# Causal attention over keys: the diagonal blocks taken last instead of first, and the key pieces loaded in rising order

## The edit

In `phase_2b` each pair now takes its key blocks in rising order, so that the four masked blocks come last, where they came first. The key pieces are issued in rising order too, where the last one came first. With 4 blocks (the first query chunk) and one piece (chunks 0 to 3) the two orders agree. The number of instructions and bytes does not change.

```diff
             def issue_k_loads(pr):
-                pcs = [npiece - 1] + list(range(npiece - 1))
-                for pc in pcs:
+                for pc in range(npiece):
                     sl = kg[0] % 3
...
-                order = list(range(max(0, kcnt - 4), kcnt)) + \
-                        list(range(0, max(0, kcnt - 4)))
+                order = list(range(kcnt))
```

## What the kernel has to compute

```python
q = jnp.einsum('bsd,hde->bhse', x, Wq)
k = jnp.einsum('bsd,hde->bhse', x, Wk)
v = jnp.einsum('bsd,hde->bhse', x, Wv)
scores = jnp.einsum('bhse,bhte->bhst', q, k)
causal = jnp.tril(jnp.ones((S, S), dtype=bool))
scores = jnp.where(causal, scores / jnp.sqrt(jnp.float32(E)), jnp.float32(-jnp.inf))
attn = jax.nn.softmax(scores, axis=-1)
out = jnp.einsum('bhst,bhte->bhse', attn, v)
```

## Baseline

| | us |
|---|---|
| median of 2 runs (5529.97 to 5564.94) | 5547.46 |
| profiled execution | 5547.04 |
| span of its slowest core (core 2) | 5545.5 |
| TensorE busy | 3424.4 (62%) |
| ScalarE busy | 1953.1 (35%) |
| VectorE busy | 1719.6 (31%) |
| GpSimd busy | 639.0 (12%) |
| mean granted TensorE clock, cores 0 to 3 and 4 to 7 | 0.761, 0.769 |
| 2825 to 2895 us (first query chunk), granted clock | 0.50 |
| 4500 to 5000 us, granted clock | 0.77 |
| 4500 to 5000 us, TensorE, ScalarE busy | 352.2, 286.0 |

### Its profile

The page is one execution under the profiler, slowest core; times in us unless marked ns, Lnnn a source line. Parts: engine busy times, 40 slices in busy tenths (PEclk is TensorE's granted clock), DMA queues, the critical chain, the costliest instruction groups (busy, mean ns, idle before and its releaser), DMA issues.

```text
span 5545.5 us, 45696 instructions; the slowest of 8 cores (5481.5 to 5545.5 us)
## 1 busy us (share of the span) xinstructions
PE 3424.4 (62%) x14217; PEld 1288.1 (23%) x14380; DVE 1719.6 (31%) x3093; ACT 1953.1 (35%) x2677; POOL 639.0 (12%) x952
## 2 busy tenths in 40 slices
PE   1157776556677756666655556666666767767772
PEld 1022222234445432222211111111111111111111
DVE  3122121243321223233213443333333232232226
ACT  0012222222222212222233434454564646647660
POOL 2100000000000000010022222121211101101100
PEclk9968778767788768888865666667777778778775
DMA  7633232211100012333210010100001110110100
GB/s 200 175 99 114 93 116 103 76 57 39 56 29 31 35 70 101 116 111 109 103 53 28 24 39 26 40 33 30 29 23 43 34 43 21 36 41 17 40 13 30
DMA packets 195295, 343.27 MB, mean 62 GB/s; under 512 B 64179, under 2 KB 93875, under 8 KB 195062
## 3 DMA queue, kind: packets, MB, share of 16 engines
q1 hardware_dynamic: 166886, 251.19, 13.8%
q0 software_dynamic: 28176, 89.15, 5.0%
HBM read 260.60 MB, written 75.50 MB: 61 GB/s over the span
## 4 chain that ended last, share of the span: by engine, by line
PE 33%; ACT 19%; DVE 18%; DMA 13%; issue 11%; POOL 4%; DVEq 1%; SPq 0%; ACTq 0%; POOLq 0%
ACT arena_b L1264 9%; PE pc L723 5%; PE psQ L1069 4%; ACT k_sb L1264 4%; DMA q_scr<-arena_b 4%; PE pc L1233 4%; PE psQ L683 3%; POOL arena_b L1273 3%; PE pc L1059 3%; DVE stat L810 2%; PE psQ L1257 2%; DMA k_scr<-arena_b 2%; PE psQ L1309 2%; PE psQ L1314 2%; DVE arena_b L807 1%
## 5 line engine op out<-in xcount | busy, mean ns | idle before, releaser
L1264 ACT ACTIVATE arena_b<-psQ,negC 128x1024 bf16<-128x1024 f32 x792 | 862.7, 1150 | 545.1 <-PE psQ L1257 494.1
L683 PE MATMUL psQ<-arena_b 128*128 128x512 bf16 x2000 | 588.5, 448 | 272.3 <-ACT arena_b L699 169.2
L1233 PE MATMUL pc<-arena_b,v_sb 128*65 128x512 bf16 x1584 | 563.5, 442 | 138.2 <-POOL arena_b L1273 119.2
L1257 PE MATMUL psQ<-arena_b 64*128 64x512 bf16 x1536 | 353.1, 451 | 297.6 <-ACT arena_b L1264 199.3
L1320 DVE COPY arena_f<-psQ 64x512 f32<-64x512 f32 x64 | 43.7, 682 | 1381.2 <-PE psQ L1309 1381.2
L1264 ACT ACTIVATE k_sb<-psQ,negC 128x1024 bf16<-128x1024 f32 x360 | 415.0, 1153 | 36.9 <-PE psQ L1257 36.2
L1273 POOL TENSOR_SCALAR_AFFINE_SELECT arena_b<-arena_b 128x512 bf16<-128x512 bf16 x384 | 298.2, 805 | 584.5 <-ACT arena_b L1264 584.5
L683 PEld LDWEIGHTS psQ<-arena_b 128*128 128x128 bf16 x2048 | 209.1, 110 | 604.6 <-issue 494.8
L1069 PE MATMUL psQ<-arena_b,k_sb 128*128 128x256 bf16 x2176 | 320.1, 298 | 7.1 <-DMA arena_f<-x 7.1
L723 PE MATMUL pc<-arena_b 128*128 128x512 bf16 x1000 | 260.1, 424 | 104.0 <-DMA arena_b<-wvT_s 51.6
L531 DVE TENSOR_REDUCE nmax<-psQ 1x1 f32<-1x512 f32 x144 | 97.7, 679 | 630.9 <-PE psQ L664 346.2
(11 more groups left out here) (178 smaller groups left out, 4094.9 us busy)
## 6 DMA issues: line engine op xcount, KB each, us to landing
arena_f<-x SPq DMA_DIRECT2D x64, 512.0 KB, 6.1
arena_f<-xs SPq DMA_DIRECT2D x64, 512.0 KB, 4.5
arena_b<-wkT_s SPq DMA_DIRECT2D x16, 1024.0 KB, 7.6
arena_b<-wqT_s SPq DMA_DIRECT2D x16, 1024.0 KB, 6.8
arena_b<-wvT_s SPq DMA_DIRECT2D x16, 1024.0 KB, 7.4
q_scr<-arena_b POOLq DMA_DIRECT2D x128, 128.0 KB, 2.2
xs<-arena_f POOLq DMA_DIRECT2D x32, 512.0 KB, 3.4
arena_b<-wkB_s SPq DMA_DIRECT2D x16, 1024.0 KB, 7.3
```

The source lines that it names most:

```text
L683: p.op("tensor", lambda e_, b=bank, ws=wslot, dc=dc, ec=ec: e_.matmul(b.ap()[:, :], wbuf[:, ws, dc % 4, ec * 128:(ec + 1) * 128], lnxT[:, ...
L1233: p.op("tensor", lambda e_, hh=hh, kc=kc, h=h, att=att, pos=pos, kcnt=kcnt: e_.matmul(pb[4 + hh].ap()[0:65, :], v_sbB[:, kc, h, :], att, s ...
L1257: p.op("tensor", lambda e_, b=bank, hh=hh, ks=kslots[ksl], koff=koff, pr=pr: e_.matmul(b.ap()[:, :], ks[hh * 64:(hh + 1) * 64, koff:koff + ...
L1264: p.op("scalar", lambda e_, ap=AP2[pos % 3], half=half: e_.activation(ap[:, :, :], psQ.ap()[:, half * 1024:(half + 1) * 1024], AF.Exp, bia ...
```

## On the chip

The edit hardly moved the run time (-0.38%).

| | before | after |
|---|---|---|
| median | 5522.22 us (42 runs) | 5503.18 us (43 runs) |
| profiled execution | 5547.04 us | 5496.4 us |
| span of the slowest core | 5545.5 us | 5494.9 us |
| first exponential of attention B to the end, mean of 8 cores | 2718.7 us | 2694.1 us |

The ratio of the time after to the time before is 0.9962, 95% interval 0.9945 to 0.9979. Against 5522 us that is 21 us less, between 12 and 30 us. The medians hold some runs in which one die ran at a lower clock, which this ratio and those of the experiments leave out. "Before" here has its median from 42 runs, where the prediction started from 5547 us of two. The two profiled spans differ by 51 us, but attention B accounts for 24.5 us only, in the mean of the cores; the rest lies ahead of it, where the program is the same.

The account below looks back on a forecast made before the run. Prediction: a pair's middle is bound by ScalarE's exponentials, its first blocks by TensorE waiting for GpSimd's masks, its end by a serial chain. Sum: 5547 - 116 + 120 + 15 = 5566 us, range 5510 to 5625 us.

Parts of the forecast that it names:

- within 2%: Whole kernel: time after the change within 2% of the time before, chance 0.92; faster by over 2% 0.03, slower 0.05.
- The masks leave the head of 56 pairs: Head of 56 of 64 pairs: TensorE waits 133.0 us for masks there; seven eighths, 116 us, goes away.
- The masks' mean of 805 ns should improve in the tail: Masks at the head average 805 ns; in the tail, with VectorE mostly done, they should get shorter; 620 ns in one pair.
- The masks come back in the tail: Tail of 56 pairs: last block's mask adds 1.24 us, backlog and wake-ups 0.9 us; some 2.15 us a pair, 120 us.
- The broadcast of the sums falls more often into the low clock: End of a pair: stalled TensorE may more often run the sums' broadcast at 1.93 instead of 1.04 us; 15 us charged.
- The key pieces hide either way: Loading of the key pieces: hidden in either order, nothing in the sum.
- The rival to slower: Tail stalls drop the clock in every pair, both broadcasts take about 0.9 us more; 5708 us, slower by over 2%, chance 0.05.
- the first term: Head of 56 pairs: 116 us of TensorE's waits for masks goes away.
- the two terms at the end of a pair: Tail and closing chain of 56 pairs: returning masks cost 120 us, low-clock broadcasts of the sums 15 us.

## Review

### Why the prediction was wrong

The prediction was 5566 us, slightly slower (19 us more than 5547); the kernel became 21 us faster (ratio 0.9962, interval 0.9945 to 0.9979), at 5503 us. The class "within 2%" was right, the direction and the range were not. Of the 63 us between 5566 and 5503 us, 25 us is the starting level: 5547 us came from two runs, the median of 42 is 5522 us. From 5522 us the same sum gives 5541 us, and the range, moved down by as much, would have held 5503 us; the direction would still have been wrong.

**The main cause of the outcome.** The change moves GpSimd's masks from the first blocks of each pair of heads to the last ones. Before it, the masks of pairs 1 and 5 of each query chunk ran beside VectorE's layer-norm passes, which read two tensors in SBUF. A mask took 1.40 us there and 0.60 to 0.66 us in all other pairs. With the diagonal blocks last the masks come after these passes (but for the chunk with 8 blocks, where they still took 0.98 us): 0.66 us a mask on average, and the two pairs went from 44.48 to 39.37 us and from 43.98 to 39.37 us, 68 us over 14 pairs. In pairs 2, 3, 4, 6 and 7 the change is a loss, 44 us in all.

Three runs show it directly. With the new order in pairs 1 and 5 alone the kernel took 0.9841 of the time before, and attention B was 68.5 us shorter in the traces, against 24.5 us with the full change. With the three two-source passes on each tile replaced by row sums, which take as long (1.22 us, against 1.23 us for an undisturbed two-source pass) but read one tensor and write one column, the old order took 0.9846 of the time before, and attention B was 95 us shorter. With this replacement in both kernels the new order was 1.25% slower than the old one, 67 us in the traces. So the change by itself is a loss of 67 us, and the end of a collision that cost 95 us turned it into a gain; some 4 us of the collision stay, in the chunk with 8 blocks. Whether the collision comes from what the passes read or from what they write was not separated by a run.

**Step by step.** The times by stage are worked out from the starts of the exponentials and the starts and ends of the value products in both traces, chunks 1 to 7, mean over the cores, summed over the 56 pairs. The head runs from a pair's first exponential to its fifth, the middle from there to the fourth from the end, the tail from there to the end of the last value product, and the closing chain from there to VectorE's last scaling.

- *The masks leave the head of 56 pairs and give back seven eighths of TensorE's 133 us of waits, 116 us.* This is the term that failed. Head and middle together became 152 us shorter (90.5 and 61.3 us): 99 us of it in the 14 pairs with the collision (7.1 us each), 53 us in the other 42 (1.3 us each). The prediction priced a wait at its own length. TensorE's idle time in this stretch did fall by 110 us, close to the 116 us, but its busy time for the same number of blocks fell by 41 us as well. A starved TensorE had stayed at the low clock: in the chunks with 16 blocks or more, pairs 1 and 5 took 17.0 us from the first exponential to the ninth at a granted clock of 0.50, and 10.5 us at 0.64 with the row sums. The row sums took 69 us out of TensorE's waits for masks (132.5 to 63.9 us, mean of the cores) and 95 us out of the pairs. That 80 of these 132.5 us lay in the 14 pairs did not change the sum, but it hid on what the sign hung.
- *The masks' mean of 805 ns should improve in the tail.* The row was read and the direction right (616 ns after), but it got no price in the sum. A mean of 805 ns over a smallest value of 602 and a median of 612 ns, which the trace also had, says that some masks take far longer; looking for those would have led to the 14 pairs.
- *The masks come back in the tail with 2.15 us a pair, 120 us.* Right in mechanism, 15 us too large: the tails grew by 104.7 us, 1.87 us a pair. The last value product starts 1.45 us after the end of the last exponential in the median, where it started 0.14 us after it.
- *The broadcast of the sums falls more often into the low clock, 15 us.* Right in direction, too small: the closing chains grew by 25.5 us, and the granted clock in them, in the chunks with 16 blocks or more, fell from 0.71 to 0.62 on average.
- *The key pieces hide either way.* Right: their order alone gave 1.0005, interval 0.9990 to 1.0020.
- *The rival to slower, the stalls in the tail drop the clock and both broadcasts are slow in every pair, 5708 us,* did not come: in the chunks with 16 blocks or more the tail had a granted clock of 0.95 to 1.00, and the closing chains grew by 0.46 us a pair, not by 1.8 us.

With the terms as measured: -151.8 + 104.7 + 25.5 and -2.5 us ahead of the first exponential of a pair gives -24 us, as the difference of attention B in the traces, where the sum forecast +19 us. Of the 43 us between them 36 us is the first term. That the two terms at the end of a pair together came to 130 us where 135 us had been forecast is in part luck: one was 15 us too large, the other 10 us too small.

These windows show the clock beside the collision, pair 1 of the last chunk: the kernel before in the collision and behind it (us, then busy us and instructions of TensorE, its weight loads, VectorE, ScalarE and GpSimd, the granted clock, the DMA share, GB/s):

```profile
5040.80:5056.30 15.50, 8.51 (x23) 1.74 (x24) 10.77 (x10) 7.58 (x7) 10.91 (x8) 0.50 0.00 0
5056.30:5076.30 20.00, 18.95 (x82) 5.30 (x81) 0.00 (x0) 19.96 (x21) 0.00 (x0) 1.00 0.00 1
```

and the kernel after, from the same pair's first exponential:

```profile
4997.30:5007.00 9.70, 8.42 (x27) 1.90 (x28) 8.75 (x10) 8.16 (x9) 0.00 (x0) 0.61 0.00 0
```

Before, TensorE was busy 8.51 us of 15.50 us at 0.50 (1.2 GHz), with 23 matmuls. After, it was busy 8.42 us of 9.70 us, with 27, and the mean clock of 0.61 says that it reached 2.4 GHz within that stretch.

On what the two engines share: the Trainium skill, SBUF — State Buffer, "Who interferes with whom", says that a VectorE instruction with two SBUF inputs contends with a GpSimd instruction that reads SBUF, and that a reduction does not. The traces agree: in pairs 1 and 5 a mask took 1.40 us with the two-source passes and 0.66 to 0.67 us with the row sums. They do not prove the part about reading, since a row sum also writes less.

### What to carry to other kernels

Before moving work of one engine, look at each instance of its instructions beside what the other engines run at that moment: a mean of 805 ns over a median of 612 ns was two populations, and the sign of the outcome lay in the slow one. A wait removed in a stretch that runs at the low clock can be worth more than its length (69 us of waits were 95 us of time). Of work moved to a serial tail, what comes behind the last exponential costs its full length in each round (a block's two masks take 1.19 us, and the last value product started 1.31 us later), while most of the rest is hidden: eight masks of 0.61 us are 4.9 us, and the tails grew by 1.87 us. When gain and loss sit in different iterations, apply the change only where it pays: in two pairs of eight it made attention B 68.5 us shorter, in all eight 24.5 us.

### What the runs showed of the hardware that was not expected

- Beside two-source passes of VectorE about one mask of GpSimd ended for each pass: eight masks of 0.61 us stretched to 11 us, most of them to 1.59 us each. VectorE paid too, but less: a pass took 1.44 us beside masks and 1.23 us without, as its lines show (operation, instances, smallest, median and largest ns), the kernel before and then after:

```profile
L1407 DVE TENSOR_TENSOR k_sb<-k_sb,arena_f x32: 1224/1444/1445, 3033.3 to 5500.2; 128x1024 f32<-128x1024 f32 x32
```
```profile
L1405 DVE TENSOR_TENSOR k_sb<-k_sb,arena_f x32: 1224/1226/1444, 3000.8 to 5449.6; 128x1024 f32<-128x1024 f32 x32
```

- A pass that reads one whole tensor is not always free of this: the layer norm's scaling (L839), which reads and writes a whole tile, took 0.81 us ahead of the masks and 1.23 us among them in the kernel with row sums in place of the two-source passes, and a mask beside it took up to 1.06 us, while the row sums stayed at 1.22 us throughout.
- TensorE kept the granted clock of 0.50 for the 15.5 us in which it was busy 8.5 us, and the clock was 1.00 in the stretch of 20 us after it, in which it was busy 18.95 us.
